# A fused attention and FFN layer on eight cores: two PSUM evacuations move from VectorE to ScalarE, and eight scalings become one broadcast multiply

## The chip, the cores and the metric

The kernel runs on the 8 cores of one Trainium2 chip. Each core takes one of the 8 batch elements (4096 tokens of 1024 numbers) and computes the whole layer for it; the cores exchange nothing. The metric is the device time in microseconds of the slowest core.

## The reference

```python
B, S, D = (8, 4096, 1024);  H, DK, DV, L = (8, 64, 64, 256)
xn = _layernorm(x)
# attention, 16 segments of 256 tokens, carried memory (mem, z)
def step(carry, inp):
    mem, z = carry
    q_s, k_s, v_s = inp
    sq = elu(q_s) + 1.0
    att_mem = sq @ mem / (sq @ z)
    sk = elu(k_s) + 1.0
    mem = mem + einsum('bhlk,bhlv->bhkv', sk, v_s)
    z = z + sk.sum(axis=-2)
    att_dot = softmax(einsum('bhik,bhjk->bhij', q_s, k_s) * scale)
    att = gate * att_mem + (1.0 - gate) * (att_dot @ v_s)
    return ((mem, z), att)
# FFN
real = einsum('bti,io->bto', xn, cos(theta + theta_noise))
imag = einsum('bti,io->bto', xn, sin(phi + phi_noise))
y = x + attention(xn) @ Wo + sqrt(real * real + imag * imag)
```

## The kernel before

The weights stay in SBUF as bf16 (`wq_b`, `wk_b`, `wv_r`, `wo_r`, and `cos_r`, `sin_r`, which are made from theta and phi in the first 180 us). Then a loop over t runs 16 chunks of 256 tokens, in two halves u = 0 and 1 of 128 tokens where rows are tokens. Each engine has its own instruction stream, written out by hand in a fixed order, and the streams meet in semaphores: an instruction that waits holds everything behind it on its engine. PSUM is eight banks `pb[0]` to `pb[7]` of 128 x 512 f32. The FFN of a chunk is done one chunk late: during chunk t TensorE runs the FFN matmuls of chunk t-1.

One chunk, in the order in which its steps depend on each other:

- L346: TensorE transposes the normalized rows `xn_bf` into banks 0, 1, 2, 5 (16 matmuls with the identity). L563: VectorE copies the four banks to `xnT_sb` as bf16. The two waits ahead of it are on the transposes (`s_xnt`) and on the FFN matmuls of two chunks before, which read the same half of `xnT_sb` (`s_ff`).
- L357, L366, L376: TensorE computes q (banks 0, 1), k (banks 2, 5) and v (banks 0, 1 again), 32, 32 and 16 matmuls in a row. It starts them when `s_xne` says that `xnT_sb` is whole.
- L567, L568: VectorE copies q to `qT_bf`; L571: it takes min(q, 0) into `scr`; L294: ScalarE takes the Exp of that; L578: VectorE makes `sqT_bf` = elu(q) + 1 from both. Between L571 and L578 VectorE copies k to `kT_bf` (L574, L575). After L578 it copies v (L583, twice), then takes min(k, 0) (L587) from the transposed k that TensorE has put back into banks 2 and 5 (L385); ScalarE takes its Exp (L297) and VectorE makes `sk_bf` (L594).
- For each u: L400 scores into banks 2 to 5; L604 row maxima on VectorE; L306 eight Exp activations on ScalarE, one for each head, bf16 into `e1_bf`, with the row sum of each into a column of `den`; L613 the reciprocals `rdb` of the eight sums (f32); L620 eight multiplications on VectorE, one for each head, of 256 elements of `e1_bf` by one column of `rdb`, into `pr_bf`; L412 TensorE transposes `pr_bf`; L633 VectorE copies that to `pT_sb`; L431, L453, L463, L472 compose the output with VectorE's `compose_dve` (L645 to L685) between them.
- The FFN matmuls of chunk t-1 (L124, called at L481 and L486) stand in TensorE's stream between scores(0) and probsT(0), and between compose(0) and probsT(1). ScalarE evacuates them (L139), GpSimd squares and adds (L246, L250, L253), ScalarE takes Ln and Exp (L149, L152) and VectorE adds the result (L159).
- At the end of a chunk VectorE makes the statistics and `xn_bf` of the next (L524 to L537), with a short chain on ScalarE between them (`ln_chain`, L277 to L285), and after L159 it updates the carried memory (L549 to L556), on which the next L346 waits.

In the stream of VectorE the order of the second half is: `mx_pr(0)`, `pte(0)`, `mx_pr(1)`, `compose_dve(0)`, `pte(1)`, `compose_dve(1)`. So the multiplications of u = 1 stand right ahead of `compose_dve(0)`. In the stream of ScalarE there is nothing between `ln_chain(t)` (at the end of chunk t-1) and the Exp of L294.

Of the kernel before, what the change touches and what calls it, by code (L numbers as in the profile page):

```python
# [9 lines left out]
AF = mybir.ActivationFunctionType  # L10
ALU = mybir.AluOpType
# [9 lines left out]
def build_nc(nch=16):  # L21
# [29 lines left out]
    xnT_sb = sbt("xnT_sb", [128, 4096], BF16)  # L51
    qT_bf = sbt("qT_bf", [128, 1024], BF16)
    sqT_bf = sbt("sqT_bf", [128, 1024], BF16)
    kT_bf = sbt("kT_bf", [128, 1024], BF16)
    sk_bf = sbt("sk_bf", [128, 1024], BF16)
    v_bf = sbt("v_bf", [128, 1024], BF16)
    e1_bf = sbt("e1_bf", [128, 4096], BF16)
    pr_bf = sbt("pr_bf", [128, 4096], BF16)
# [23 lines left out]
    rdb = sbt("rdb", [128, 16], F32)  # L82
# [8 lines left out]
    pb = [pst(f"pb{i}", [128, 512]) for i in range(8)]  # L91
# [5 lines left out]
    s_xnt = sem("s_xnt"); s_xne = sem("s_xne")  # L97
    s_qt = sem("s_qt"); s_qte = sem("s_qte")
    s_mq = sem("s_mq"); s_eq = sem("s_eq"); s_sq = sem("s_sq")
    s_kt = sem("s_kt"); s_kte = sem("s_kte"); s_knt = sem("s_knt")  # L100
# [11 lines left out]
    with es:  # L112
# [143 lines left out]
        @blk.scalar  # L256
        def _(sc):
            sc.wait_ge(s_bld, 32)
            sc.activation(grow_bf[:, :], brow[:, :], AF.Sigmoid).then_inc(s_ia, 1)
            sc.drain().then_inc(s_ia, 1)  # L260
            for i in range(2):
                dst = cos_r if i == 0 else sin_r
                for p in range(NTH):
                    sc.wait_ge(s_tl, 32 * (i * NTH + p + 1))
                    if i == 0:
                        sc.wait_ge(s_ig, 1)
                        sc.activation(dst[:, 2048 * p:2048 * (p + 1)],
                                      stage[:, :], AF.Sin,
                                      bias=cbias[:, 0:1]).then_inc(s_ia, 1)
                    else:  # L270
                        sc.activation(dst[:, 2048 * p:2048 * (p + 1)],
                                      stage[:, :], AF.Sin).then_inc(s_ia, 1)
            smv3 = smv[:, :].rearrange("p (u c) -> p u c", c=2)

            def ln_chain(tt):
                sc.wait_ge(s_ln, tt + 1)
                sc.activation(lnv[:, :], smv3[:, :, 1:2], AF.Ln,  # L277
                              bias=cbias[:, 1:2])
                sc.drain()
                sc.activation(rstd[:, :], lnv[:, :], AF.Exp, scale=-0.5)  # L280
                sc.drain()
                sc.activation(negr[:, :], rstd[:, :], AF.Copy, scale=-1.0)
                sc.drain()
                for u in range(2):
                    sc.activation(negmr[:, u:u + 1], smv[:, 2 * u:2 * u + 1],  # L285
                                  AF.Copy, scale=negr[:, u:u + 1])
                sc.drain().then_inc(s_lnc, 1)  # L287

            for t in range(nch):
                pp = 2048 * (t % 2)  # L290
                if t == 0:
                    ln_chain(0)
                sc.wait_ge(s_mq, t + 1)
                sc.activation(scr[:, 1024:2048], scr[:, 0:1024],  # L294
                              AF.Exp).then_inc(s_eq, 1)
                sc.wait_ge(s_mk, t + 1)
                sc.activation(scr[:, 3072:4096], scr[:, 2048:3072],  # L297
                              AF.Exp).then_inc(s_ek, 1)
                for u in range(2):
                    sc.wait_ge(s_mx, 2 * t + u + 1)  # L300
                    for h in range(8):
                        jb = 2 * (h % 2) + (h // 4)
                        ib = (h // 2) % 2
                        c = 8 * u + 2 * jb + ib
                        sl = pb[2 + jb][:, 256 * ib:256 * ib + 256]
                        sc.activation(e1_bf[:, 2048 * u + 256 * h:  # L306
                                            2048 * u + 256 * h + 256],
                                      sl, AF.Exp, bias=negms[:, c:c + 1],
                                      scale=0.125, accum_out=den[:, c:c + 1])
                    sc.drain().then_inc(s_e1, 1)  # L310
                    if t >= 1:
                        ffn_evac(sc, t - 1, u)
                        if u == 1:
                            ffn_mag(sc, t - 1, 0)
                            ffn_mag(sc, t - 1, 1)
                    if u == 1 and t + 1 < nch:
                        ln_chain(t + 1)
            for u in range(2):
                ffn_evac(sc, nch - 1, u)
            ffn_mag(sc, nch - 1, 0)  # L320
            ffn_mag(sc, nch - 1, 1)

        @blk.tensor
        def _(t_):
# [11 lines left out]
            for t in range(nch):  # L336
                pp = 2048 * (t % 2)
# [70 lines left out]
                def peprobsT(u):  # L408
                    t_.wait_ge(s_pr, 2 * t + u + 1)
                    for h in range(8):  # L410
                        for kt in range(2):
                            li = t_.matmul(pb[2 + h // 2][:, 256 * (h % 2) + 128 * kt:  # L412
                                                     256 * (h % 2) + 128 * kt + 128],
                                      pr_bf[:, 2048 * u + 256 * h + 128 * kt:
                                            2048 * u + 256 * h + 128 * kt + 128],
                                      ident_sb[:, :], start=True, stop=True)
                    li.then_inc(s_pt, 1)

# [93 lines left out]
        def _(v):  # L512
# [30 lines left out]
            for t in range(nch):  # L543
# [3 lines left out]
                if t >= 1:  # L547
# [8 lines left out]
                    v.tensor_scalar_add(mz3[:, :, 64:65],  # L556
                                        z32[:, :].unsqueeze(2),
                                        1.0 / 64.0).then_inc(s_me, 1)
                v.wait_ge(s_xnt, t + 1)
                if t >= 2:  # L560
                    v.wait_ge(s_ff, 8 * (t - 2) + 8)
                for j in range(4):
                    li = v.tensor_copy(xnT_sb[:, pp + 512 * j:pp + 512 * j + 512],  # L563
                                       pb[[0, 1, 2, 5][j]][:, :])
                li.then_inc(s_xne, 1)
                v.wait_ge(s_qt, t + 1)
                v.tensor_copy(qT_bf[:, 0:512], pb[0][:, :])  # L567
                v.tensor_copy(qT_bf[:, 512:1024],  # L568
# [1 line left out]
                v.drain()  # L570
                v.tensor_scalar_min(scr[:, 0:1024], qT_bf[:, :],  # L571
                                    0.0).then_inc(s_mq, 1)
                v.wait_ge(s_kt, t + 1)
                v.tensor_copy(kT_bf[:, 0:512], pb[2][:, :])  # L574
                v.tensor_copy(kT_bf[:, 512:1024],  # L575
                              pb[5][:, :]).then_inc(s_kte, 1)
                v.wait_ge(s_eq, t + 1)
                v.scalar_tensor_tensor(sqT_bf[:, :], qT_bf[:, :], 0.0,  # L578
                                       scr[:, 1024:2048], ALU.max,
# [21 lines left out]
                def mx_pr(u):  # L601
# [11 lines left out]
                    v.reciprocal(rdb[:, 8 * u:8 * u + 8],  # L613
                                 den[:, 8 * u:8 * u + 8])
                    v.drain()
                    for h in range(8):
                        jb = 2 * (h % 2) + (h // 4)
                        ib = (h // 2) % 2
                        c = 8 * u + 2 * jb + ib
                        li = v.tensor_scalar_mul(  # L620
                            pr_bf[:, 2048 * u + 256 * h:2048 * u + 256 * h + 256],
                            e1_bf[:, 2048 * u + 256 * h:2048 * u + 256 * h + 256],
                            rdb[:, c:c + 1])
                    li.then_inc(s_pr, 1)

                def pte(u):
                    v.wait_ge(s_pt, 2 * t + u + 1)
# [101 lines left out]
```

## Time and profile before

| | us |
|---|---|
| three runs | 1640.32, 1642.76, 1684.46 |
| median | 1642.76 |
| the profiled execution | 1639.75 |
| its span on the slowest core (core 3) | 1638.1 |
| the other cores' spans | 1627.5 to 1636.1 |

| engine | busy us | share of the span | instructions |
|---|---|---|---|
| TensorE | 748.2 | 46% | 5125 |
| VectorE | 695.3 | 42% | 1439 |
| ScalarE | 338.4 | 21% | 828 |
| GpSimd | 222.7 | 14% | 129 |

No engine is busy for half of the span. The page of the profile lists the busy time of the engines, the clock that was granted to TensorE, the chain of work that ended last, and the costliest groups of instructions. The chain is what sets the end: it is followed back from the last instruction, at each step to what released it.

### The profile page before, as it was taken

What the parts mean: (1) busy time and instruction counts of PE and PEld (TensorE: products, weight loads), DVE (VectorE), ACT (ScalarE), POOL (GpSimd) and SP (SyncE); (2) the same over time, 40 slices, a digit from 0 to 9 for tenths busy, and PEclk for the clock granted to TensorE, in tenths of its full rate; (3) what the DMA queues carried; (4) which work ended last, traced back from release to release, by engine and by line L of the source; (5) the groups of instructions that cost most, each with busy time, mean ns of one, the idle gap of its engine ahead of it and who ended that gap; (6) DMA issues with size and microseconds to landing.
All of it is one profiled execution on the core that took longest, in us unless ns stands there. A gap on an engine that the chain in (4) does not pass through costs nothing.

```text
span 1638.1 us, 14798 instructions; the slowest of 8 cores (1627.5 to 1638.1 us)
## 1 busy us (share of the span) xinstructions
PE 748.2 (46%) x5125; PEld 419.4 (26%) x5125; DVE 695.3 (42%) x1439; ACT 338.4 (21%) x828; POOL 222.7 (14%) x129
## 2 busy tenths in 40 slices
PE   0000326554544546454555445564555455464644
PEld 0000213232322323232323223232323123232322
DVE  0000355354454545354545545453535445454541
ACT  0101110212121211212121212112121212122222
POOL 1101000111111110201111111102011111111023
PEclk9999956767677867677677767676776768686777
DMA  9455100010101000010101010000101010100001
GB/s 179 103 127 118 38 0 28 1 53 1 54 1 53 1 26 28 1 53 0 54 0 54 1 54 1 26 28 0 53 1 54 0 53 1 44 10 1 28 1 51
DMA packets 18123, 56.51 MB, mean 34 GB/s; under 512 B 1217, under 2 KB 5249, under 8 KB 18050
## 3 DMA queue, kind: packets, MB, share of 16 engines
q0 software_dynamic: 8000, 20.97, 6.3%
q1 hardware_dynamic: 10050, 34.59, 6.1%
q8 instruction: 42, 0.69, 0.2%
q14 instruction: 31, 0.25, 0.1%
HBM read 41.98 MB, written 16.78 MB: 36 GB/s over the span
## 4 chain that ended last, share of the span: by engine, by line
PE 38%; DVE 29%; DMA 9%; ACT 9%; issue 6%; DVEq 5%; ACTq 3%; POOL 1%; POOLq 0%
PE pb L124 12%; PE pb L472 7%; PE pb L357 5%; DVE pT_sb L633 5%; ACT e_bf L306 5%; DVE negm L604 4%; PE pb L366 3%; PE pb L376 3%; DMA stage<-th 3%; ACTq L310 3%; DVE xnT_sb L563 2%; DVE attT_bf L670 2%; DMA stage<-thn 2%; DMA stage<-phn 2%; DVE out_sb L159 2%
## 5 line engine op out<-in xcount | busy, mean ns | idle before, releaser
L246 POOL TENSOR_TENSOR stage<-fscr 128x1024 f32<-128x1024 bf16 x32 | 62.1, 1942 | 1211.8 <-ACT fscr L139 769.8
L346 PE MATMUL pb<-ident_sb,xn_bf 128*128 128x128 bf16 x256 | 29.8, 308 | 317.9 <-DVE xn_bf L537 173.7
L124 PE MATMUL pb<-cos_r,xnT_sb 128*128 128x512 bf16 x512 | 150.3, 459 | 26.0 <-DVE out_sb L685 26.0
L306 ACT ACTIVATE e_bf<-pb,negms 128x256 bf16<-128x256 f32 x256 | 117.4, 485 | 195.8 <-DVE negms L609 195.8
L633 DVE CAST pT_sb<-pb 128x512 bf16<-128x512 f32 x128 | 79.5, 683 | 175.6 <-PE pb L412 175.6
L472 PE MATMUL pb<-wo_r,attT_bf 128*128 128x512 bf16 x256 | 113.5, 623 | 71.8 <-DVE attT_bf L670 71.8
L139 ACT ACTIVATE fscr<-pb 128x512 bf16<-128x512 f32 x128 | 74.7, 597 | 346.3 <-PE pb L124 337.4
L124 PE MATMUL pb<-sin_r,xnT_sb 128*128 128x512 bf16 x512 | 122.4, 395 | 45.5 <-ACT fscr L139 45.5
L346 PEld LDWEIGHTS pb<-ident_sb,xn_bf 128*128 128x128 bf16 x256 | 26.0, 142 | 318.8 <-issue 318.8
L357 PE MATMUL pb<-xnT_sb,wq_b 128*128 128x256 bf16 x512 | 86.7, 349 | 44.9 <-DVE xnT_sb L563 44.9
L463 PE MATMUL pb<-ident_sb,amn_bf 128*128 128x128 bf16 x128 | 18.7, 300 | 191.9 <-DVE amn_bf L661 191.9
L537 DVE TENSOR_SCALAR xn_bf<-x_sb,rstd,negmr 128x1024 bf16<-128x1024 f32 x32 | 24.6, 810 | 191.7 <-ACTq L287 191.7
L604 DVE TENSOR_REDUCE negm<-pb 128x2 f32<-128x512 f32 x128 | 79.5, 683 | 34.1 <-PE pb L400 34.1
L124 PEld LDWEIGHTS pb<-cos_r,xnT_sb 128*128 128x128 bf16 x512 | 56.1, 114 | 124.3 <-issue 91.0
L357 PEld LDWEIGHTS pb<-xnT_sb,wq_b 128*128 128x128 bf16 x512 | 62.5, 124 | 68.9 <-issue 48.7
L124 PEld LDWEIGHTS pb<-sin_r,xnT_sb 128*128 128x128 bf16 x512 | 50.6, 101 | 114.7 <-issue 61.9
L620 DVE TENSOR_SCALAR pr_bf<-e_bf,rdb 128x256 bf16<-128x256 bf16 x256 | 77.7, 377 | 2.5
L400 PE MATMUL pb<-kT_bf,qT_bf 64*128 64x256 bf16 x256 | 25.9, 329 | 111.6 <-DVE sk_bf L594 67.8
L253 POOL TENSOR_TENSOR stage<-stage 128x1024 f32<-128x1024 f32 x32 | 74.9, 2341 | 4.6
L294 ACT ACTIVATE scr<-scr 128x1024 f32<-128x1024 f32 x16 | 16.9, 1057 | 281.9 <-DVE scr L571 281.9
L682 DVE TENSOR_TENSOR out_sb<-x_sb,pb 128x512 f32<-128x512 f32 x32 | 22.0, 688 | 123.4 <-PE pb L472 123.4
L250 POOL TENSOR_TENSOR stage<-fscr 128x1024 f32<-128x1024 bf16 x32 | 65.1, 2034 | 43.8 <-ACT fscr L139 37.8
(89 smaller groups left out, 1141.0 us busy)
## 6 DMA issues: line engine op xcount, KB each, us to landing
x_sb<-x SPq DMA_DIRECT2D x16, 1024.0 KB, 4.9
y<-out_sb SPq DMA_DIRECT2D x16, 1024.0 KB, 4.3
stage<-th POOLq DMA_DIRECT2D x4, 1024.0 KB, 5.9
stage<-thn POOLq DMA_DIRECT2D x4, 1024.0 KB, 9.1
stage<-ph POOLq DMA_DIRECT2D x4, 1024.0 KB, 5.3
stage<-phn POOLq DMA_DIRECT2D x4, 1024.0 KB, 8.5
wq_b<-wq POOLq DMA_DIRECT2D x1, 1024.0 KB, 16.8
wk_b<-wk POOLq DMA_DIRECT2D x1, 1024.0 KB, 22.0
```

Of the source, the lines that this page charges most:

```text
L124: li = t_.matmul(pb[6 + half][:, :], xnT_sb[:, ppf + 256 * dt + 128 * u: ppf + 256 * dt + 128 * u + 128], w_s[:, 1024 * dt + 512 * half: 1 ...
L139: sc.activation(fscr[:, 1024 * mi + 512 * half: 1024 * mi + 512 * half + 512], pb[6 + half][:, :], AF.Copy).then_inc(s_sqf, 1)
L246: g.tensor_mul(stage[:, 0:1024], fscr[:, 0:1024], fscr[:, 0:1024])
L250: g.tensor_mul(stage[:, 1024:2048], fscr[:, 1024:2048], fscr[:, 1024:2048])
L253: g.tensor_add(stage[:, 0:1024], stage[:, 0:1024], stage[:, 1024:2048]).then_inc(s_ss, 1)
L306: sc.activation(e1_bf[:, 2048 * u + 256 * h: 2048 * u + 256 * h + 256], sl, AF.Exp, bias=negms[:, c:c + 1], scale=0.125, accum_out=den[:, ...
L346: li = t_.matmul(pb[xmap[dt // 2]][:, 128 * (2 * (dt % 2) + u): 128 * (2 * (dt % 2) + u) + 128], xn_bf[:, 1024 * u + 128 * dt: 1024 * u + ...
L357: li = t_.matmul(pb[mt // 2][:, 256 * (mt % 2): 256 * (mt % 2) + 256], wq_b[:, 512 * kt + 128 * mt: 512 * kt + 128 * mt + 128], xnT_sb[:, ...
L472: li = t_.matmul((bh0 if half == 0 else bh1)[:, :], attT_bf[:, 128 * ft:128 * ft + 128], wo_r[:, 1024 * ft + 512 * half: 1024 * ft + 512 * ...
L604: v.reduce_max(negm[:, 8 * u + 2 * j:8 * u + 2 * j + 2], pb[2 + j][:, :].rearrange("p (i c) -> p i c", c=256), axis=AX.X, negate=True)
L620: li = v.tensor_scalar_mul(pr_bf[:, 2048 * u + 256 * h:2048 * u + 256 * h + 256], e1_bf[:, 2048 * u + 256 * h:2048 * u + 256 * h + 256], r ...
L633: li = v.tensor_copy(dst_, src_)
```

## The change

Three edits, with no change to what is computed.

1. The four copies that make `xnT_sb` and the two that make `kT_bf` leave VectorE's stream. ScalarE does them, as activations with the function Copy, with the same waits. In its stream they stand ahead of the wait for `s_mq`, that is ahead of the Exp of L294, in the order xnT, kT, Exp.
2. The eight multiplications by a column of `rdb` become one `tensor_tensor` multiply over 8 x 256 elements, whose second operand is `rdb` (f32) broadcast along the 256.
3. For that, the heads lie in `e1_bf` and `pr_bf` in the order of the columns of `den`. The Exp activations (L306) write there and the transposes (L412) read there; their number, their order in time and their sizes stay.

```diff
@@ scalar stream, per chunk
                 if t == 0:
                     ln_chain(0)
+                sc.wait_ge(s_xnt, t + 1)
+                if t >= 2:
+                    sc.wait_ge(s_ff, 8 * (t - 2) + 8)
+                for j in range(4):
+                    li = sc.activation(xnT_sb[:, pp + 512 * j:pp + 512 * j + 512],
+                                       pb[[0, 1, 2, 5][j]][:, :], AF.Copy)
+                li.then_inc(s_xne, 1)
+                sc.wait_ge(s_kt, t + 1)
+                sc.activation(kT_bf[:, 0:512], pb[2][:, :], AF.Copy)
+                sc.activation(kT_bf[:, 512:1024], pb[5][:, :],
+                              AF.Copy).then_inc(s_kte, 1)
                 sc.wait_ge(s_mq, t + 1)
                 sc.activation(scr[:, 1024:2048], scr[:, 0:1024],
                               AF.Exp).then_inc(s_eq, 1)
@@ Exp of the scores
-                        c = 8 * u + 2 * jb + ib
+                        c2 = 2 * jb + ib
+                        c = 8 * u + c2
                         sl = pb[2 + jb][:, 256 * ib:256 * ib + 256]
-                        sc.activation(e1_bf[:, 2048 * u + 256 * h:
-                                            2048 * u + 256 * h + 256],
+                        sc.activation(e1_bf[:, 2048 * u + 256 * c2:
+                                            2048 * u + 256 * c2 + 256],
                                       sl, AF.Exp, bias=negms[:, c:c + 1],
                                       scale=0.125, accum_out=den[:, c:c + 1])
@@ transposes of the probabilities: pr_bf is read at 256 * c2 in place of 256 * h
@@ vector stream
-                v.wait_ge(s_xnt, t + 1)
-                if t >= 2:
-                    v.wait_ge(s_ff, 8 * (t - 2) + 8)
-                for j in range(4):
-                    li = v.tensor_copy(xnT_sb[:, pp + 512 * j:pp + 512 * j + 512],
-                                       pb[[0, 1, 2, 5][j]][:, :])
-                li.then_inc(s_xne, 1)
...
-                v.wait_ge(s_kt, t + 1)
-                v.tensor_copy(kT_bf[:, 0:512], pb[2][:, :])
-                v.tensor_copy(kT_bf[:, 512:1024],
-                              pb[5][:, :]).then_inc(s_kte, 1)
...
-                    for h in range(8):
...
-                        li = v.tensor_scalar_mul(
-                            pr_bf[:, 2048 * u + 256 * h:2048 * u + 256 * h + 256],
-                            e1_bf[:, 2048 * u + 256 * h:2048 * u + 256 * h + 256],
-                            rdb[:, c:c + 1])
-                    li.then_inc(s_pr, 1)
+                    v.tensor_tensor(
+                        pr_bf[:, 2048 * u:2048 * u + 2048].rearrange(
+                            "p (c q) -> p c q", q=256),
+                        e1_bf[:, 2048 * u:2048 * u + 2048].rearrange(
+                            "p (c q) -> p c q", q=256),
+                        rdb[:, 8 * u:8 * u + 8].unsqueeze(2).broadcast_to(
+                            [128, 8, 256]),
+                        ALU.mult).then_inc(s_pr, 1)
```

## Rows read from the trace of the kernel before

**Rows 1.** From the waits: engine and line, releaser: total us, times, longest.
```profile
PE pb L463 <- DVE amn_bf L661: 191.9, 32, 10.0
```

**Rows 2.** The chain in order of time, one chunk: start, us, what.
```profile
890.24 5.54 PE pb L357 x32
895.78 3.49 PE pb L366 x32
899.27 3.47 PE pb L376 x16
```

**Rows 3.** VectorE's timeline in the same chunk: start, us, instruction, idle before.
```profile
887.61 2.48 DVE L563 CAST xnT_sb<-pb 128x512 bf16<-128x512 f32 x4 [2.40 <-PE pb L346]
...
899.38 0.69 DVE L574 CAST kT_bf<-pb 128x512 bf16<-128x512 f32 x1 [1.42 <-PE pb L366]
...
900.58 1.21 DVE L578 SCALAR_TENSOR_TENSOR sqT_bf<-qT_bf,scr 128x1024 bf16<-128x1024 bf16 x1
901.72 0.68 DVE L583 CAST v_bf<-pb 128x512 bf16<-128x512 f32 x1
902.83 0.69 DVE L583 CAST v_bf<-pb 128x512 bf16<-128x512 f32 x1 [0.43 <-PE pb L376]
903.44 1.28 DVE L587 TENSOR_SCALAR scr<-pb 128x512 f32<-128x512 f32 x2
```

**Rows 4.** ScalarE's timeline, evacuations of the FFN, and its Exp of the same chunk.
```profile
898.05 1.06 ACT L294 ACTIVATE scr<-scr 128x1024 f32<-128x1024 f32 x1 [18.09 <-DVE scr L571]
...
915.11 1.08 ACT L139 ACTIVATE fscr<-pb 128x512 bf16<-128x512 f32 x2 [0.26 <-issue]
917.83 0.60 ACT L139 ACTIVATE fscr<-pb 128x512 bf16<-128x512 f32 x1 [1.64 <-PE pb L124]
```

**Rows 5.** Timeline around the multiplications of u = 0 and u = 1, same chunk.
```profile
915.25 3.29 DVE L620 TENSOR_SCALAR pr_bf<-e_bf,rdb 128x256 bf16<-128x256 bf16 x8
915.85 3.61 PE L124 MATMUL pb<-sin_r,xnT_sb 128*128 128x512 bf16 x16 [2.62 <-ACT fscr L139]
...
930.82 1.66 DVE L620 TENSOR_SCALAR pr_bf<-e_bf,rdb 128x256 bf16<-128x256 bf16 x8
932.40 0.17 DVE L645 RECIPROCAL rmb<-pb 128x4 f32<-128x4 f32 x1
```

**Rows 6.** Groups by line and form: count, busy us, mean ns, idle before.
```profile
L571 DVE TENSOR_SCALAR scr<-qT_bf 128x1024 f32<-128x1024 bf16 x16 | 11.1, 694 | 1.5
L658 DVE TENSOR_TENSOR amn_bf<-pb,m2t 128x256 bf16<-128x256 f32 x32 | 13.6, 425 | 2.4
```

**Rows 7.** VectorE's timeline: a pair of two-operand additions and what follows it.
```profile
881.62 2.35 DVE L159 TENSOR_TENSOR out_sb<-out_sb,magb 128x1024 f32<-128x1024 f32 x2
883.89 0.67 DVE L549 TENSOR_TENSOR mem<-mem,pb 64x512 f32<-64x512 f32 x1
```

**Rows 8.** Timeline of chunk 0: TensorE's transposes of the probabilities of u = 0.
```profile
213.43 1.87 PE L412 MATMUL pb<-ident_sb,pr_bf 128*128 128x128 bf16 x16 [9.33 <-DVE pr_bf L620]
```

**Rows 9.** Windows over chunks 3 and 11: length, PE, PEld, DVE, ACT, POOL, clock, DMA.
```profile
438.90:527.10 88.20, 44.29 (x320) 25.12 (x320) 43.56 (x90) 19.90 (x51) 12.59 (x6) 0.75 0.07 25
1159.70:1251.80 92.10, 48.30 (x320) 26.49 (x320) 43.55 (x90) 19.89 (x51) 12.59 (x6) 0.70 0.07 24
```

**Rows 10.** The chain: where chunks 1 and 15 begin, of 16 such rows.
```profile
259.35 1.88 PE pb L346 x16
...
1521.05 1.88 PE pb L346 x16
```

**Rows 11.** The chain: the FFN matmuls of the two chunks of rows 9.
```profile
469.22 3.61 PE pb L124 x16
495.94 7.07 PE pb L124 x32
...
1189.77 5.30 PE pb L124 x16
1218.19 8.84 PE pb L124 x32
```

More of the change, by code:

```diff
@@ L410, in peprobsT @@
                     for h in range(8):
+                        c2 = 2 * (2 * (h % 2) + (h // 4)) + ((h // 2) % 2)
                         for kt in range(2):
@@ L413, in peprobsT @@
                                                      256 * (h % 2) + 128 * kt + 128],
-                                      pr_bf[:, 2048 * u + 256 * h + 128 * kt:
-                                            2048 * u + 256 * h + 128 * kt + 128],
+                                      pr_bf[:, 2048 * u + 256 * c2 + 128 * kt:
+                                            2048 * u + 256 * c2 + 128 * kt + 128],
                                       ident_sb[:, :], start=True, stop=True)
@@ L615, in mx_pr @@
                     v.drain()
-                    for h in range(8):
-                        jb = 2 * (h % 2) + (h // 4)
-                        ib = (h // 2) % 2
-                        c = 8 * u + 2 * jb + ib
-                        li = v.tensor_scalar_mul(
-                            pr_bf[:, 2048 * u + 256 * h:2048 * u + 256 * h + 256],
-                            e1_bf[:, 2048 * u + 256 * h:2048 * u + 256 * h + 256],
-                            rdb[:, c:c + 1])
-                    li.then_inc(s_pr, 1)
+                    v.tensor_tensor(
[6 more added lines that the diff above has]
+                        ALU.mult).then_inc(s_pr, 1)
                 def pte(u):
```

## The prediction

> **What bounds the kernel now.** I read the page first, for the share of each engine (none is busy for half of the span), then the chain of work that ended last, then the timelines of one chunk along that chain. What is to be seen is a single file: TensorE, VectorE and ScalarE hand one piece of work to each other and wait. TensorE waits for VectorE ahead of L463, 191.9 us in 32 waits [rows 1]; ScalarE sits idle for 18.09 us before the Exp of L294 [rows 4]. So an instruction costs what it adds to this file, not what it adds to an engine's busy time. The pieces that the change touches lie at three places of it: the copies of xnT between L346 and L357, the stretch from the end of the k matmuls to L587, and the multiplications of u = 1 ahead of `compose_dve(0)`.
>
> A chunk takes 90.12 us in the mean, (1521.05 - 259.35) / 14 [rows 10], but not evenly. Chunk 3 takes 88.20 us and chunk 11 takes 92.10, with the same VectorE work (43.56 and 43.55 us), more TensorE time (44.29 and 48.30 us) and a lower granted clock (0.75 and 0.70) [rows 9]. The difference sits in the FFN matmuls: 3.61 and 7.07 us in the one, 5.30 and 8.84 us in the other [rows 11]. The work is equal; it ran at 2.4 GHz for a longer or a shorter part. That matters for the range below.
>
> **The copies of xnT.** VectorE needs 2.48 us for the four, from 887.61, and TensorE starts q at 890.24 [rows 2, 3]. ScalarE has the same form of instruction in L139: one takes 0.60 us, two in a row 1.08, so a further one adds 0.48 [rows 4]. Four take 0.60 + 3 x 0.48 = 2.04 us. ScalarE is free there (it has waited for 18 us by L294, [rows 4]), the waits ahead of the copies are the same two, and the FFN matmuls of two chunks before are long done. Gain 0.44 us a chunk.
>
> **The copies of kT, and what they stand in front of.** The k matmuls end at 895.78 + 3.49 = 899.27 [rows 2]. In the kernel before, the Exp of L294 was done by then (898.05 + 1.06 = 899.11, [rows 4]). Now ScalarE's stream has the copies of kT ahead of it, and they wait for k; so Exp, whose input is ready about a microsecond before, is held behind them, and behind Exp waits L578 on VectorE. Step by step: the copies start at 899.38, as VectorE's did [rows 3]; Exp at 899.38 + 2 x 0.48 = 900.34; it ends at 901.40 with its 1.06 us [rows 4]; with 0.11 for the handover (as 899.27 to 899.38) L578 starts at 901.51 where it started at 900.58. Its pace to the next is 901.72 - 900.58 = 1.14 us, so the first copy of v starts at 902.65, the second, with a pace of 903.44 - 902.83 = 0.61, at 903.26, and L587 at 903.87 where it was at 903.44 [rows 3]. VectorE had 0.43 us of idle time before the second copy of v, which was waiting for TensorE; that and the two copies that it no longer makes soak up half of the delay, not all. Cost 0.43 us a chunk. The two copies taken from VectorE thus bring nothing, and the gain of xnT is given back. kT itself is wanted only by L385, behind the v matmuls, which end 3.47 us after k [rows 2]; it is covered.
>
> Bounds for both moves. If activations did not overlap at all (0.60 each), xnT would save 0.08 and the Exp would start 0.24 later, a net loss of 0.59 a chunk, 9.4 us over 16. If the held Exp had some cover that I do not see, the 0.44 would stay, a gain of 7.0 us.
>
> The Trainium skill (ScalarE: Activation LUTs, What ACT_TABLE_LOAD costs) gives an activation without pointer operands 186 ns and 0.833 ns an element, with 93 ns of overlap between neighbours. At 512 elements that is an estimated pace of 0.52 us where the trace has 0.48; by it the two moves would net to a loss of 0.20 us a chunk and the sum would stand 3.2 us higher. I keep the trace's number.
>
> **The multiplication of u = 1.** The eight take 932.40 - 930.82 = 1.58 us up to the next instruction, which is `compose_dve(0)` [rows 5]; amn, made there, is what TensorE waits for at L463, so this is on the path in each of the 16 chunks [rows 1]. The trace has no two-operand multiply of 2048 elements. The additions of L159 (two SBUF operands, 1024 elements) have a pace of (883.89 - 881.62) / 2 = 1.135 us and a duration of 2.35 - 1.135 = 1.215 [rows 7]; a 256-element one takes 0.425 [rows 6]. That is 1.03 ns an element, so 2048 take 1.215 + 1.054 = 2.27 us, and 2.27 - 0.08 = 2.19 up to the next instruction. Cost 2.19 - 1.58 = 0.61 us a chunk. Bounds: if it ran as fast as L571, a one-operand instruction (1024 elements in 0.694, pace 0.61), it would take 1.22 us, a gain of 0.36 (5.8 us in all); if the broadcast cut it into eight pieces of the 256-element price, 8 x 0.42 = 3.4, a loss of 1.8 (29 us in all). I take the rate of L159, which has two SBUF operands too.
>
> The Trainium skill (VectorE: DVE Perf Modes, The perf-mode tier table) speaks against this edit: a multiplication by a per-partition scalar may run at four elements a cycle in bf16, a `tensor_tensor` at two at best, and at one with an fp32 operand, which `rdb` is. By its figure of 2293 ns the estimate would be that of the rows. It makes the faster bound unlikely.
>
> **The multiplication of u = 0.** It starts at 915.25 and would end at 917.52; its reader L412 stands behind the sin matmuls, which end at 915.85 + 3.61 = 919.46 [rows 5]. Hidden, as the eight are now, with 3.29 us. Without that cover it would cost 0.61. In chunk 0 there are no FFN matmuls, and TensorE waits for it [rows 8]: 0.61 us once. The reordering of the heads changes no size and no count: nothing.
>
> **Sum.** 16 x (0.61 - 0.44 + 0.43) + 0.61 = 10.2 us. Against the profiled execution that is 1639.75 + 10.2 = 1650.0 us. The median of the three runs is 3.0 us above the profiled execution and the lowest 0.6 us; I put half of that on top: **1651.5 us**, 0.5% above before. About 2% is what a measurement of this kernel can tell from no change, and this is inside it.
>
> **Rivals.**
> - *The clock takes the long form (slower).* All that follows a shifted instruction meets TensorE's clock at another moment. About half of the chunks are long now, (90.12 - 88.20) / 3.90 = 49%. If all became long, the end would move by 14 x (92.10 - 90.12) = 27.7 us, to 1679 us. The line of 2%, 1675.6 us, is crossed when the mean chunk grows by (1675.6 - 1651.5) / 14 = 1.7 us beyond my sum, that is with 93% long chunks. For it: the lengths come in runs and depend on nothing but the clock [rows 9, 11]. Against it: 0.6 us is small beside the 3.9 between the forms, so it should remix them rather than choose one. The Trainium skill (TensorE: Matmul & The Clock Gate, Part 1) says that the gate looks at activity on a schedule of its own which does not start with the kernel, which fits that equal chunks differ.
> - *The clock takes the short form.* All short, 14 x (90.12 - 88.20) = 26.9 us less, 1624.6 us; still within 2%. The same evidence, and the slowest of eight cores sets the time, so every core would have to get it.
> - *The multiply is as cheap as a one-operand instruction.* 16 x (-0.36) in place of 16 x 0.61, 1651.5 - 15.5 - 1.0 for chunk 0 = 1635 us. Against it: L159 is at half of L571's rate.
> - *The multiply pays for eight pieces.* 16 x 1.8 in place of 9.8, and 1.2 more in chunk 0: 1672 us. Against it: nothing in the trace shows a broadcast that does.
> - *The held Exp is hidden anyway.* 16 x 0.43 less, 1644.6 us. For it: I count a delay of 0.93 us of which half is soaked up; a little more slack somewhere would take the rest.
>
> **Chances.** The sum, with the clock's mix about as it is (1643 to 1660): 0.60. A clearly longer mix, 1660 to 1679: 0.17. A clearly shorter one: 0.08. Cheap multiply 0.03, eight pieces 0.03, hidden Exp 0.09. The likeliest case is the forecast. The range takes in the hidden Exp, half of the way to either form of the clock and most of the cheap and dear multiply: 1638 to 1669 us. Over 2% slower needs nearly all of the longer mix or the dear multiply with some of it: 0.06. Over 2% faster would be below 1610 us, under every case here: 0.02. Within 2%: 0.92.
>
> **What the profile would show.** Four copies of xnT on ScalarE in about 2.04 us and q starting 2.2 us, not 2.6, after the first of them starts; the Exp of L294 about 1.1 us after k ends, VectorE waiting for it ahead of L578, and L587 4.6 us, not 4.17, after k ends; 32 multiplies of about 2.27 us, the one of u = 1 followed at once by the reciprocals. VectorE's busy time falls, by 96 copies, and the span does not. I am wrong if L587 keeps its distance from k, if the multiply is far from 2.27 us, or if the windows over whole chunks show a mean that differs from 90.7 us by more than these pieces: then the clock has taken another form.

## The result and the profile after

The changed kernel takes 1665.59 us (median of 9 runs) against 1640.20 us for the kernel before (10 runs): 25.4 us more, a ratio of 1.0151 with a 95% interval of 1.0140 to 1.0162. It is slower by a small and well measured amount. In some executions one of the two dies shows a lower clock and the time is longer (1684.46 and 1693.35 us here); the ratios in this document leave those out. The forecast had 1651.5 us: the time lies inside the range around it, but the change is 25 us where the sum said 10.

What the prediction worked out instruction by instruction came as it was worked out. Line numbers move a little from kernel to kernel: the old L578 is L580 in the changed kernel, the old L587 is L589, and L346 is L358. The groups by line of the changed kernel (line, engine, operation, tiles and sizes, count, busy us, mean ns, idle before):

```profile
L246 POOL TENSOR_TENSOR stage<-fscr 128x1024 f32<-128x1024 bf16 x32 | 77.5, 2423 | 1225.8 <-ACT fscr L139 772.7 <-ACT magb L152 453.1
L618 DVE TENSOR_TENSOR pr_bf<-e_bf,rdb 128x2048 bf16<-128x2048 bf16 x32 | 73.4, 2293 | 2.4
L297 ACT ACTIVATE xnT_sb<-pb 128x512 bf16<-128x512 f32 x64 | 33.0, 603 | 116.6 <-PE pb L358 116.6
```

The multiply takes 2.293 us (2.27 was worked out).

ScalarE's timeline of one chunk of the changed kernel, on core 5, its slowest:

```profile
902.01 2.06 ACT L297 ACTIVATE xnT_sb<-pb 128x512 bf16<-128x512 f32 x4 [7.63 <-PE pb L358]
913.01 0.60 ACT L301 ACTIVATE kT_bf<-pb 128x512 bf16<-128x512 f32 x1 [8.93 <-PE pb L378]
913.50 0.59 ACT L302 ACTIVATE kT_bf<-pb 128x512 bf16<-128x512 f32 x1
913.98 1.06 ACT L305 ACTIVATE scr<-scr 128x1024 f32<-128x1024 f32 x1
```

and the chain of waits there (start, us, what), for k and v:

```profile
909.42 3.49 PE pb L378 x32
912.91 3.45 PE pb L388 x16
```

and VectorE's timeline:

```profile
915.14 1.23 DVE L580 SCALAR_TENSOR_TENSOR sqT_bf<-qT_bf,scr 128x1024 bf16<-128x1024 bf16 x1 [3.54 <-ACT scr L305]
916.29 1.28 DVE L585 CAST v_bf<-pb 128x512 bf16<-128x512 f32 x2
917.48 1.28 DVE L589 TENSOR_SCALAR scr<-pb 128x512 f32<-128x512 f32 x2
...
946.84 2.29 DVE L618 TENSOR_TENSOR pr_bf<-e_bf,rdb 128x2048 bf16<-128x2048 bf16 x1
949.05 0.18 DVE L646 RECIPROCAL rmb<-pb 128x4 f32<-128x4 f32 x1
```

The four copies of xnT take 2.06 us (2.04 worked out), and q starts 2.21 us after the first of them (2.63 before, [rows 2, 3]). VectorE waits 3.54 us for the Exp ahead of L580, where it did not wait for it before. k ends at 912.91; Exp starts 1.07 us later, L580 2.23 us, and L589 4.57 us after k, where the old L587 came at 4.17 [rows 2, 3]. From the multiply to the next instruction it is 2.21 us, where the eight took 1.58 [rows 5]. So the terms are +0.63, -0.42 and +0.40 us a chunk: 0.61 together, and 10 us in all. The rest, 15 us, is not in the pieces that the change touches.

Most of it is in TensorE's part of the chunks. The chain on core 3 of the changed kernel, where three chunks in a row begin:

```profile
715.52 1.88 PE pb L358 x16
...
807.73 1.88 PE pb L358 x16
...
899.87 1.88 PE pb L358 x16
```

92.21 and 92.14 us, the length of the long chunks of before. On all eight cores six chunks in a row (5 to 10) take 92.1 to 92.5 us. The other eight of core 3 are not held there: they take 89.2 to 94.2 us, and the 94.2 is above both forms that the prediction knew. The mean from chunk 1 (260.65) to chunk 15 (1541.56) is 91.49 us, where it was 90.12 [rows 10]. Windows over a long and a short chunk (length, busy us of PE, PEld, DVE, ACT, POOL, granted clock, DMA share, GB/s):

```profile
715.50:807.70 92.20, 47.98 (x320) 26.41 (x320) 39.42 (x70) 22.93 (x57) 13.61 (x6) 0.70 0.07 24
...
1360.20:1449.40 89.20, 45.35 (x321) 25.96 (x322) 39.41 (x70) 22.93 (x57) 13.61 (x6) 0.73 0.07 25
```

VectorE and ScalarE are equal in the two; TensorE is busy 2.6 us longer in the long one at a granted clock of 0.70 in place of 0.73; [rows 9] show the same kind of pair. At 2.4 GHz a group of 16 FFN matmuls takes 3.61 us. The sin group of u = 0 took 3.61 or 5.30 us and nothing between, in both kernels on core 3: 5.30 in four of the chunks 1 to 15 before and in ten of them now (ten on core 5 too). Six times 1.69 us is 10.1 us, and that is what all sin matmuls together grew by. Their group in the page of the kernel before (core 3), then in that of the changed kernel (core 5):

```profile
L124 PE MATMUL pb<-sin_r,xnT_sb 128*128 128x512 bf16 x512 | 122.4, 395 | 45.5 <-ACT fscr L139 45.5
```

```profile
L124 PE MATMUL pb<-sin_r,xnT_sb 128*128 128x512 bf16 x512 | 132.5, 419 | 48.2 <-ACT fscr L139 48.2
```

So some 10 of the 15 us are matmuls of the same number and size that ran at 1.2 GHz for longer. The remaining 5 us were not traced to a place. The mean granted clock of the whole run hardly shows it (0.748 before and 0.746 now on core 3), since it counts the time in which TensorE waits too.

### The profile page after: what moved, and what is told of

Same layout as the page of the kernel before. It is cut to its first block, busy times and chain, and to the rows that moved or that the text cites. A ratio compares the mean times of both kernels' runs of the same rounds, so it can differ in the third digit from the quotient of the medians.

```text
span 1661.5 us, 14574 instructions; the slowest of 8 cores (1656.0 to 1661.5 us)
## 1 busy us (share of the span) xinstructions
PE 756.3 (46%) x5125; PEld 421.4 (25%) x5125; DVE 632.5 (38%) x1119; ACT 386.7 (23%) x924; POOL 238.0 (14%) x129
## 4 chain that ended last, share of the span: by engine, by line
PE 39%; DVE 25%; ACT 11%; DMA 9%; DVEq 6%; issue 6%; ACTq 3%; POOL 1%; POOLq 0%
PE pb L124 12%; PE pb L485 7%; PE pb L369 5%; DVE pT_sb L634 5%; ACT e_bf L318 5%; DVE negm L606 4%; PE pb L378 3%; PE pb L388 3%; DMA stage<-th 3%; ACTq L322 3%; DVEq L648 2%; DVE attT_bf L671 2%; DMA stage<-thn 2%; DMA stage<-phn 2%; ACT xnT_sb L297 2%
## 5 line engine op out<-in xcount | busy, mean ns | idle before, releaser
L246 POOL TENSOR_TENSOR stage<-fscr 128x1024 f32<-128x1024 bf16 x32 | 77.5, 2423 | 1225.8 <-ACT fscr L139 772.7
L358 PE MATMUL pb<-ident_sb,xn_bf 128*128 128x128 bf16 x256 | 29.9, 311 | 318.5 <-DVE xn_bf L550 173.6
L124 PE MATMUL pb<-sin_r,xnT_sb 128*128 128x512 bf16 x512 | 132.5, 419 | 48.2 <-ACT fscr L139 48.2
L358 PEld LDWEIGHTS pb<-ident_sb,xn_bf 128*128 128x128 bf16 x256 | 26.1, 145 | 319.4 <-issue 319.4
L412 PE MATMUL pb<-kT_bf,qT_bf 64*128 64x256 bf16 x256 | 26.5, 335 | 118.2 <-DVE sk_bf L596 74.4
L618 DVE TENSOR_TENSOR pr_bf<-e_bf,rdb 128x2048 bf16<-128x2048 bf16 x32 | 73.4, 2293 | 2.4
L573 DVE CAST qT_bf<-pb 128x512 bf16<-128x512 f32 x16 | 11.1, 692 | 162.0 <-PE pb L369 162.0
L250 POOL TENSOR_TENSOR stage<-fscr 128x1024 f32<-128x1024 bf16 x32 | 64.8, 2026 | 38.5 <-ACT fscr L139 33.6
```

The costliest lines, as they stand in the source:

```text
L124: li = t_.matmul(pb[6 + half][:, :], xnT_sb[:, ppf + 256 * dt + 128 * u: ppf + 256 * dt + 128 * u + 128], w_s[:, 1024 * dt + 512 * half: 1 ...
L246: g.tensor_mul(stage[:, 0:1024], fscr[:, 0:1024], fscr[:, 0:1024])
L250: g.tensor_mul(stage[:, 1024:2048], fscr[:, 1024:2048], fscr[:, 1024:2048])
L358: li = t_.matmul(pb[xmap[dt // 2]][:, 128 * (2 * (dt % 2) + u): 128 * (2 * (dt % 2) + u) + 128], xn_bf[:, 1024 * u + 128 * dt: 1024 * u + ...
L618: v.tensor_tensor(pr_bf[:, 2048 * u:2048 * u + 2048].rearrange("p (c q) -> p c q", q=256), e1_bf[:, 2048 * u:2048 * u + 2048].rearrange("p ...
```

## The experiments

**Theory** (the clock): the change costs its 10 us, and the shifts move pieces of a chunk against the points at which TensorE's clock rises and falls, so that more of its matmuls run at 1.2 GHz. **Rival** (direct harm): the copies on ScalarE or the broadcast multiply cost more than their own duration, or make others slower: GpSimd's L246 went from 1942 to 2423 ns in the mean.

### Halves of the change, and a plain delay

e1 keeps the broadcast multiply and undoes the moves.

```diff
-                sc.wait_ge(s_xnt, t + 1)
...
-                sc.activation(kT_bf[:, 0:512], pb[2][:, :], AF.Copy)
...
+                v.wait_ge(s_xnt, t + 1)
...
+                v.tensor_copy(kT_bf[:, 0:512], pb[2][:, :])
...
```

> Only the broadcast multiply and the order of the heads that it needs; the copies stay on VectorE. Worked out from the instructions alone, 16 x 0.61 + 0.61 = 10.4 us over the kernel before, about 1650. The theory of the clock (a chunk that grows by 0.6 us lets TensorE run more of its FFN matmuls at 1.2 GHz) expects clearly more, 1658 to 1667, with long sin groups of 5.30 us in most chunks and granted clocks in each chunk as in the changed kernel. The rival that the copies on ScalarE do the extra harm expects 1650.

Measured: 1666.02 us, ratio to the kernel before 1.0135 (1.0114 to 1.0156): in the range of the theory. Without the copies on ScalarE the kernel is as slow as the changed one, 23 us over the kernel before where the multiply's own work sums to 10.4.

e2 is the other half, the copies on ScalarE and the eight multiplies kept.

> Only the copies of xnT and kT on ScalarE, in the order of the change; the eight multiplies stay. From the instructions 16 x (0.43 - 0.44) = 0. The theory of the clock expects 1640, within 4 us of the kernel before, and about the same mix of long and short chunks, since no chunk changes its length. The rival that the copies do the extra harm expects 1650 to 1655.

Measured: 1670.74 us, ratio 1.0169 (1.0150 to 1.0188). This missed what the theory had said (1640) and also the rival's 1650 to 1655: an edit whose instructions sum to nothing costs 28 us, and by itself that speaks for some harm of the copies. Its chain on core 3 has chunks of 92.0 to 92.4 us, from the third on:

```profile
621.17 1.88 PE pb L357 x16
713.22 1.88 PE pb L357 x16
805.35 1.88 PE pb L357 x16
```

with a granted clock of 0.733 on this core (0.748 before), and its sin matmuls on this core took 18.2 us more than the 122.4 of before:

```profile
L124 PE MATMUL pb<-sin_r,xnT_sb 128*128 128x512 bf16 x512 | 140.6, 438 | 48.1 <-ACT fscr L139 48.1
```

The cos matmuls add another 6.9 us (157.2 for 150.3), so together they account for 25 of the 28 us. The expectation had taken the length of a chunk for the only thing that matters. But q, k and v start 0.42 us earlier and all behind L587 starts when it did, so the pieces moved against each other with no change of the sum.

e3 moves xnT alone; the copies of kT stay on VectorE.

```diff
@@ scalar stream
...
+                for j in range(4):
+                    li = sc.activation(xnT_sb[:, pp + 512 * j:pp + 512 * j + 512],
+                                       pb[[0, 1, 2, 5][j]][:, :], AF.Copy)
+                li.then_inc(s_xne, 1)
@@ vector stream
...
-                    li = v.tensor_copy(xnT_sb[:, pp + 512 * j:pp + 512 * j + 512],
-                                       pb[[0, 1, 2, 5][j]][:, :])
...
```

> Only the copies of xnT on ScalarE; kT stays on VectorE, so nothing stands ahead of the Exp of min(q, 0). From the instructions 16 x -0.42 = -6.7 us, 1633. The theory of the clock allows 1620 to 1640, because the mix of long and short chunks changes with the length of a chunk in either direction; a count of long chunks below that of the kernel before would speak for it. A rival without a clock effect expects 1633 within 2 us.

Measured: 1624.43 us, ratio 0.9882 (0.9858 to 0.9906): 18.4 us less, where the instructions give 6.7; the rival's 1633 is missed. The granted clock is 0.756 to 0.760 on all cores. What the instructions do not explain goes the other way here.

e4 has no part of the change, only an addition that nothing reads:

```diff
+    padt = sbt("padt", [128, 512], F32)
...
                 mx_pr(1)
+                v.tensor_add(padt[:, 0:512], x_sb[:, pp:pp + 512],
+                             x_sb[:, pp + 1024:pp + 1024 + 512])
                 compose_dve(0)
```

> The kernel before with one addition of 512 f32 elements on VectorE, which nothing reads, between the multiplies of u = 1 and compose_dve(0): a plain delay of about 0.60 us a chunk at the place where the broadcast multiply costs its 0.61. The theory of the clock expects the time of e1_mult_only within 3 us (less 0.6 for chunk 0), 1657 to 1667, though no operation of the change is in it. The rival that the multiply itself harms (its SBUF port, its reads, TensorE's reading of what it wrote) expects 16 x 0.60 = 9.6 us, 1650.

Measured: 1669.12 us, ratio 1.0156 (1.0124 to 1.0188), 3 us over e1 and 2 above the range expected, and far from the rival's 1650. 26 us for 16 x 0.60 = 9.6 us of added work. VectorE's timeline, and the chain on core 3:

```profile
952.63 0.69 DVE L695 TENSOR_TENSOR padt<-x_sb 128x512 f32<-128x512 f32 x1
953.23 0.18 DVE L646 RECIPROCAL rmb<-pb 128x4 f32<-128x4 f32 x1
```

```profile
623.17 1.88 PE pb L347 x16
715.43 1.88 PE pb L347 x16
807.44 1.88 PE pb L347 x16
```

92.26 and 92.01 us here, and 91.8 to 92.4 in eleven of the 14 chunks of this core. Neither a broadcast multiply nor a Copy on ScalarE is needed for the extra time; 0.6 us at this place is enough.

e5 doubles the delay (the addition over 1024 elements, 1.13 us up to the next instruction).

> As e4_delay_512 with an addition of 1024 elements: a plain delay of about 1.13 us a chunk on VectorE ahead of compose_dve(0). Without a clock effect the time over the kernel before is 16 x 1.13 = 18 us, and 8.5 us more than e4_delay_512. The theory of the clock, as e4_delay_512 bears it out (chunks of 92.0 to 92.3 us one after another on every core), expects that the chunks are held at that length and the second half microsecond costs little: 1664 to 1674, that is within 5 us of e4_delay_512's 1669.

Measured: 1646.31 us, ratio 1.0040 (1.0027 to 1.0053). The expected number was missed by some 20 us: the longer delay makes the kernel 23 us faster than the shorter one, and costs 5.7 us where its work sums to 18. Its chunks on core 3 do not stay at one length, 89.65, 89.35 and 91.23 us here:

```profile
438.48 1.88 PE pb L347 x16
528.14 1.88 PE pb L347 x16
617.49 1.88 PE pb L347 x16
708.72 1.88 PE pb L347 x16
```

and the granted clock is 0.756 to 0.759, against 0.735 to 0.750 in e4. On this core the sin matmuls took 122.4 us as before, and the cos matmuls 9.5 us less:

```profile
L125 PE MATMUL pb<-cos_r,xnT_sb 128*128 128x512 bf16 x512 | 140.8, 437 | 26.0 <-DVE out_sb L686 26.0
```

A cost that each instruction carries with it cannot do this. It supports the theory's cause and refutes the form that I had given it (chunks that stay at 92 us).

### The order of Exp and kT

e8 is the changed kernel with the Exp of min(q, 0) ahead of the copies of kT in ScalarE's stream.

```diff
-                sc.wait_ge(s_kt, t + 1)
-                sc.activation(kT_bf[:, 0:512], pb[2][:, :], AF.Copy)
...
                 sc.wait_ge(s_mq, t + 1)
                 sc.activation(scr[:, 1024:2048], scr[:, 0:1024],
                               AF.Exp).then_inc(s_eq, 1)
+                sc.wait_ge(s_kt, t + 1)
+                sc.activation(kT_bf[:, 0:512], pb[2][:, :], AF.Copy)
...
```

> The changed kernel with the Exp of min(q, 0) ahead of the copies of kT in ScalarE's stream. From the instructions the delay of L587 by 0.43 us a chunk goes: 16 x -0.43 = -6.9 us from the changed kernel, 1659. The theory of the clock leaves 1640 to 1668 open, since a chunk is then 0.17 us longer than in the kernel before; if the chunks are held at 92.1 to 92.2 us again, the gain is lost and it stays at 1662 to 1668.

Measured: 1628.06 us, ratio 0.9936 (0.9912 to 0.9960), 37 us below the changed kernel and below the kernel before too, and so below all that was expected (1640 to 1668). k ends at 892.25 + 3.49 = 895.74 in the chain on core 3. VectorE's timeline there has L580 waiting for Exp for 1.26 us only, idle time back ahead of the second copy of v, and L589 4.17 us after the end of k, as in the kernel before:

```profile
892.25 3.49 PE pb L378 x32
```

```profile
895.69 1.22 DVE L580 SCALAR_TENSOR_TENSOR sqT_bf<-qT_bf,scr 128x1024 bf16<-128x1024 bf16 x1 [1.26 <-ACT scr L301]
...
899.30 0.69 DVE L585 CAST v_bf<-pb 128x512 bf16<-128x512 f32 x1 [1.03 <-PE pb L388]
899.91 1.28 DVE L589 TENSOR_SCALAR scr<-pb 128x512 f32<-128x512 f32 x2
```

So the term of 0.43 us was real. But 7 us of the 37 are that term; the chain on core 3 shows the rest, chunks at the length of the short ones:

```profile
616.58 1.88 PE pb L358 x16
705.27 1.88 PE pb L358 x16
793.98 1.88 PE pb L358 x16
```

88.69 and 88.71 us, where the changed kernel had 92.2; the sin group of u = 0 took 5.30 us in one of the chunks 1 to 15 of this core (ten in the changed kernel).

### The clock taken out of the comparison

A cleaner test makes the clock the same in both kernels. Matmuls that nothing reads, into a bank that is free at that point, keep TensorE busy where it only waits (here ahead of the transposes and ahead of L463, with the counts of e15):

```diff
+        def keep(t_, bank, n):
+            for _ in range(n):
+                t_.matmul(pb[bank][:, :], ident_sb[:, :],
+                          wq_b[:, 0:512], start=True, stop=True)
...
+                    keep(t_, 6, 45)
...
+                    keep(t_, 1, 42 if u == 0 else 8)
```

The first try filled two gaps only.

> The kernel before with matmuls that nothing reads in the two gaps of TensorE of about 10 us in each chunk: 36 of 512 columns ahead of the transposes of xn (bank 6) and 36 ahead of L463 of u = 0 (bank 1). If the granted clock then stays at 2.4 GHz, the parts that ran at 1.2 GHz shorten: transposes 1.88 to 0.95, q by 1.7, the two groups of L472 from 3.58 to 1.8 each, the FFN groups of long chunks by up to 3.5. A short chunk would go from 88.2 to about 81 us and all chunks would have one length: about 1500 to 1540 us. If the clock does not follow, or the added matmuls are late, the time is that of the kernel before or up to 60 us more.

> The changed kernel with the same added matmuls as e6_before_warm. If the clock is held up in both, only the instructions are left of the change: 16 x (0.61 - 0.44 + 0.43) + 0.61 = 10 us over e6_before_warm, within 3 us. The rival that the copies or the multiply do harm of their own expects 20 us or more between the two, as between the kernels without the added matmuls (25 us).

Measured: 1618.88 us (0.9872, 0.9857 to 0.9886) and 1647.57 us (1.0036, 1.0004 to 1.0068). e6 is far above the 1500 to 1540 expected: the granted clock rose to 0.84 but not to 1. Chunks of 92.1 us were still there in e7, and its cores spread from 1617.5 to 1653.3 us. The two differ by 28.7 us where the theory said 10, which is what the rival had said; but the clock was far from held in either, so this pair decides nothing.

Then all gaps but one.

> The kernel before with matmuls that nothing reads (128 x 512, into banks that are free at that point) in every gap of TensorE: 38 ahead of the transposes, 10 ahead of q, 15 ahead of scores(0), 10 ahead of scores(1), 38 and 7 ahead of the two L463, 8 ahead of each L472, 6 behind L472 of u = 0, 10 ahead of L431 of u = 1. In e6_before_warm, with two gaps filled, the clock still fell between L463 and L472 (L472 took 3.59 us). With all gaps filled the theory of the clock expects 2.4 GHz throughout a chunk: L472 at 1.8 us, transposes at 0.95, q at 3.5, sin and cos at 3.6 each, chunks of 80 to 83 us that are all alike within 0.3 us, and 1490 to 1540 us in all. If the added matmuls are late by themselves, up to 1640.

> The changed kernel with the same added matmuls as e9_before_full. With the clock out of the comparison the change should cost what its instructions cost, 0.60 us a chunk and 10 us in all over e9_before_full, between 7 and 13. If instead the copies or the multiply harm in a way that does not go through TensorE's clock, the two kernels differ by 20 us or more, as without the added matmuls.

Measured: 1549.44 us (0.9421, 0.9394 to 0.9447), a little above the 1490 to 1540 expected, and 1568.99 us (0.9550, 0.9526 to 0.9573); granted clock 0.96 in both, and sin of u = 0, behind the gap that was left, still at 4.9 to 6.5 us in every chunk of core 3. The difference is 19.6 us, outside the 7 to 13 of the theory and just under the 20 of the rival.

Then the gap between cos and sin, too, and the moves by themselves.

> As e9_before_full, with 9 more added matmuls in the one gap that was left, between cos and sin of u = 0 (sin took 6.38 us there where 3.61 is its time at 2.4 GHz), and 6 in place of 10 ahead of q. Theory of the clock: sin at 3.6, granted clock above 0.98, chunks of 81 to 82 us all alike, 1500 to 1520 us.

> The changed kernel with the same added matmuls. In e10 the difference to e9 was 19.6 us and not 10; its trace shows an added matmul group ahead of q that ran at 1.2 GHz and was late, and sin at 5.16 in place of 3.61. With the clock pinned the theory of the clock expects 10 us over e11, 7 to 13. A rival with harm outside the clock expects the 20 us again.

> Only the copies of xnT and kT on ScalarE, in the order of the change (as e2_moves_only, which was 28 us slower than the kernel before though its instructions sum to 0), with the same added matmuls. Theory of the clock: within 3 us of e11. A rival in which the copies on ScalarE harm by themselves: 20 to 30 us over e11.

> The copies on ScalarE with the Exp of min(q, 0) ahead of those of kT, the eight multiplies kept, with the same added matmuls. From the instructions 16 x -0.43 = -7 us against e11: about 1500, the lowest of all. If ordering Exp first does not free L587, it equals e13.

Measured: e11 1516.97 us, e13 1518.47, e14 1515.45, and e12 1565.83 (0.9247, 0.9254, 0.9238 and 0.9544 of the kernel before). The moves cost 1.5 us here, where they had cost 28 with the clock free: nothing of their own, within the 3 us expected. e14 gained 1.5 us over e11 where 7 was summed, and its clock was a little lower (0.984). And the whole change stood 49 us above e11, where 7 to 13 was expected, with a granted clock of 0.95 in place of 0.989. TensorE's timeline of e12 on core 6 shows where (idle time before in brackets):

```profile
967.05 5.30 PE L132 MATMUL pb<-sin_r,xnT_sb 128*128 128x512 bf16 x16 [2.20 <-ACT fscr L147]
...
977.33 8.38 PE L115 MATMUL pb<-wq_b,ident_sb 128*128 128x512 bf16 x37
987.90 0.38 PE L499 MATMUL pb<-ident_sb,amn_bf 128*128 128x128 bf16 x4 [2.20 <-DVE amn_bf L688]
988.12 3.22 PE L115 MATMUL pb<-wq_b,ident_sb 128*128 128x512 bf16 x8
991.14 2.29 PE L509 MATMUL pb<-wo_r,attT_bf 128*128 128x512 bf16 x8
```

The added matmuls run out 2.20 us before L499 may start, the next 8 of them take 3.22 us (groups of 8 at 2.4 GHz take 1.89 in these kernels) and push the output matmuls back: the added work itself was late. The granted clock from 988.1 to 991.1 is 0.57. In e11, on core 6 too, the same place has a shorter idle end, and the 8 behind it take 1.89:

```profile
1035.78 0.38 PE L486 MATMUL pb<-ident_sb,amn_bf 128*128 128x128 bf16 x4 [1.52 <-DVE amn_bf L687]
```

So the longer multiply lengthens the idle end of this gap, from 1.52 to 2.20 us, and in e12 the clock fell behind it. The length of an idle end is not all that counts, though: ahead of sin e11 has 2.19 us too, and its sin took 3.61.

Last, more added matmuls in these ends, which makes them shorter but not nothing: ahead of L499 of u = 0 e16 still has 1.31 us on core 6.

> As e11_before_full2 with more added matmuls where its gaps still left TensorE idle for 1 to 2.2 us: 45 ahead of the transposes, 17 between cos and sin of u = 0, 18 and 11 ahead of the scores, 42 and 8 ahead of the two L463, 12 ahead of L431 of u = 1. Theory of the clock: granted clock above 0.99, no chunk longer than the others by over 0.5 us, 1505 to 1518 us.

> The changed kernel with the added matmuls of e15. In e12 the clock still fell (0.95 against 0.989 in e11) in the idle ends of two gaps, for 3.4 us at a time. Theory of the clock: with these ends filled the difference between the kernels comes down from 49 us to that of the instructions, 10 us, 6 to 15. If it stays above 20 us at an equal granted clock, something other than the clock is at work.

> e14_best_full2 (copies on ScalarE, Exp of min(q, 0) ahead of the copies of kT, eight multiplies) with the added matmuls of e15. From the instructions 7 us below e15, 1498 to 1511.

One core of e15, the kernel before, and of e16, the changed one (span, mean granted clock); all others lie between 0.988 and 0.991 too:

```profile
core 0: 1510.2 us, clock 0.990
```

```profile
core 0: 1524.2 us, clock 0.991
```

Measured: e15 1517.24 us, e16 1526.64, e17 1512.18 (0.9227, 0.9286 and 0.9195 of the kernel before). At an equal clock the change costs 9.4 us, inside the 6 to 15 expected; its instructions had been summed to 10.2. The chain on core 3, e15 and then e16:

```profile
501.46 1.07 PE pb L359 x16
583.37 1.07 PE pb L359 x16
```

```profile
588.03 1.07 PE pb L371 x16
670.49 1.07 PE pb L371 x16
```

81.91 us in e15, 82.46 in e16: 0.55 us in such a chunk. The rival is refuted: at an equal clock the change costs no more than its instructions add to the path, though GpSimd's squaring is still slowed in e16 (2422 ns in the mean). The order with Exp first gains 5.1 us over e15 where 7 was summed (1512.18 is just above the 1498 to 1511 expected), and e17 is the fastest kernel of the study: 8% below the kernel before (ratio 0.9195, 0.9145 to 0.9245).

## Why the prediction was right or wrong

- **The path as a single file, priced by what an instruction adds to it.** Right as far as the pieces go, and only at an equal clock. e16 against e15 is the test: 9.4 us measured, 10.2 summed.
- **xnT on ScalarE, -0.44 us.** Right: -0.42 in the trace of the changed kernel. The trace's pace for activations (0.48 to 0.49 us) was the better one, not the 0.52 that the prediction had estimated from the Trainium skill (ScalarE: Activation LUTs, What ACT_TABLE_LOAD costs).
- **kT ahead of Exp, +0.43 us.** Right: L589 moved by 0.40, and e8 puts it back at 4.17 us after k. The rival of a hidden Exp is out.
- **The multiply, +0.61 us.** Right: 2.293 us, 0.63 more up to the next instruction. The 2293 ns of the Trainium skill (VectorE: DVE Perf Modes, The perf-mode tier table) is the number of the trace. Both of the other prices (1.22 and 3.4 us) are out.
- **u = 0 hidden, the order of the heads nothing.** The multiply of u = 0 ended ahead of its reader; e1 and e4, with and without the new order, agree within 3.1 us.
- **The step that failed** is in the rivals: "0.6 us is small beside the 3.9 between the forms, so it should remix them rather than choose one". The sum left the clock's term at zero, on the ground that a small shift changes little. It was 15 us, larger than all the others together; 10 of it is the sin group of u = 0 at 5.30 us in six more chunks. Two runs show what stood in the step's place: 0.60 us of plain delay cost 26 us (e4), and 1.13 us of it cost 5.7 (e5). At an equal clock the term is gone (e15, e16). The profile had the means to doubt the step: four chunks between 91.8 and 92.15 us came in a row. I had read the forms as a mix of independent chunks. The equal chunks in a row look like a state in which each one leaves the next in the same position against the clock; no run tests that by itself.
- **The sign of being wrong** that the prediction gave last came true: a mean chunk of 91.49 us where its sum made 90.7.
- **The range.** The time lies in 1638 to 1669 us because the range reached half of the way to the long form of the clock, not because the sum was near.
- **The bounds of that rival** (1624.6 and 1679 us) held for all kernels with the clock left alone but e3, at 1624.43, whose instructions are 6.7 us shorter. They are no real bounds: single chunks of 93.5 to 94.4 us in the changed kernel are above the long form. The longer mix, which came, had a chance of 0.17.

What stays open: which shift leads to which state. The runs give 1624, 1628, 1640, 1646, 1666, 1669 and 1671 us for shifts between -0.42 and +1.13 us a chunk, in no order of size, and I have no rule that would have told them ahead. e2 shows that the sum of the shifts is not enough to know; their places count. And some 5 of the 15 us of the changed kernel have no place yet.

## What to carry to other kernels

When TensorE alternates between bursts and waits, and its granted clock with it, work out what an edit adds to the path, and then treat the clock as a term of its own with both signs: compare long and short iterations in the trace, and look for lengths that repeat from one to the next. A plain delay of the same size, put where the edit costs its time, is a cheap control: if it costs as much as the edit, the edit is not to blame. Better, close the gaps with matmuls that nothing reads, up to their ends; that made this kernel 7.7% faster by itself (e15), and only then did small edits show their own price. On ScalarE, an evacuation that waits for a later matmul group belongs behind the activation whose input is there already.

## What the runs showed of the hardware that was not expected

- From a granted clock of 0.748 to one of 0.990 the kernel before went from 1640 to 1517 us, with the same useful work and some 2800 added matmuls of 512 columns.
- In e12 the clock fell behind gaps that were idle for their last 2.20 us (8 matmuls in 3.22 us in place of 1.89, sin in 5.30 in place of 3.61), while e11, which has 2.19 us ahead of its sin, kept 0.989. Filling a gap in part is a gamble: e12 is 39 us above e16, which differs only in the number of added matmuls.
- Iterations can repeat one length that is not that of their work, some of them on all cores at once: 92.1 to 92.5 us for six chunks of the changed kernel, 92.0 to 92.4 from the third chunk on in core 3 of e2, 88.7 for five in a row in e8.
- GpSimd's L246 of u = 0, which starts while the multiply is running, took 2.95 us in place of 1.93 (the mean over both halves is in the groups above); it was hidden. The Trainium skill (SBUF — State Buffer, Who interferes with whom) says that a VectorE instruction with two SBUF inputs contends with a GpSimd instruction that reads SBUF. The trace agrees: the multiply had 1.20 us left to run when L246 started, and L246 took 1.02 us longer.
